# D times x moved from a diagonal matmul on TensorE to an add on VectorE, in a Mamba-2 block on eight cores

## What was changed

The diagonal matrix, its two matmuls in a block and its making on GpSimd are gone. VectorE takes each half of y out of PSUM with one scalar_tensor_tensor, yd = hs * D + y (D as a column of one number per partition, yd a new f32 tile), and then multiplies yd by the gate. `dve_y(oc - 1)` now stands ahead of `dve_xw(NOC + oc)` in VectorE's list, and the multiplication by norm_weight is a function of its own, `dve_yn`, behind it. In `dve_xw` Xw is made ahead of Xp, and Xp has its own semaphore, `xp_rd`. The waits for banks 4 and 5 go by `ydr` (y taken with D x). In `pe_y` the loops over k and j change places: all four chunks of head 0 come first, then all four of head 1, and the first matmul of each starts the sum.

```diff
@@ pe_xt
-        if q > 0:
+        if q > NOC:
+            t.wait_ge(xp_rd.h, xp_rd.at(q - 1))
+        elif q > 0:
             t.wait_ge(xw_rd.h, xw_rd.at(q - 1))
@@ pe_ds
             if c in (0, 4) and oc > 0:
-                t.wait_ge(ygr.h, ygr.at((oc - 1, c // 4)))
+                t.wait_ge(ydr.h, ydr.at((oc - 1, c // 4)))
@@ pe_y
-        t.wait_ge(dg_rd.h, dg_rd.at(oc))
+        t.wait_ge(xp_rd.h, xp_rd.at(NOC + oc))
...
         for half in range(2):
-            t.matmul(pb[4 + half][:, :], diag[oc % 2][:], hs_v[oc % 2][:, half * 512:(half + 1) * 512],
-                     start=True, stop=False)
-            for k in range(4):
-                c = half * 4 + k
-                for j in range(2):
+            for j in range(2):
+                for k in range(4):
+                    c = half * 4 + k
                     o = pb[4 + half][j * 64:(j + 1) * 64, k * 128:(k + 1) * 128]
                     t.matmul(o, Xp[oc % 2][:, c * 128 + j * 64: c * 128 + j * 64 + 64],
-                             E_v[j][:, c * 128:(c + 1) * 128], start=False, stop=False)
+                             E_v[j][:, c * 128:(c + 1) * 128], start=(k == 0), stop=False)
                     mm = t.matmul(o, Sbf[:, c * 128 + j * 64: c * 128 + j * 64 + 64],
                                   cea[j][:, c * 128:(c + 1) * 128], start=False, stop=(k == 3))
@@ dve_xw
-        if q >= NOC:
-            v.tensor_mul(by_head(Xp[q % 2]), by_head(pt6), heads(dt_own, oc))
         v.tensor_mul(by_head(Xw[q % 2]), by_head(pt6),
                      heads(w_own if q >= NOC else w_prev, oc)).then_inc(xw_rd.h, xw_rd.up(q))
+        if q >= NOC:
+            v.tensor_mul(by_head(Xp[q % 2]), by_head(pt6), heads(dt_own, oc)).then_inc(xp_rd.h, xp_rd.up(q))
@@ dve_y
             v.wait_ge(yf.h, yf.at((oc, half)))
+            if oc > 0:
+                v.wait_ge(ygr.h, ygr.at((oc - 1, half)))
+            v.scalar_tensor_tensor(yd[:, b], hs_v[oc % 2][:, b], dcol[:, oc:oc + 1], pb[4 + half][:, :],
+                                   ALU.mult, ALU.add).then_inc(ydr.h, ydr.up((oc, half)))
+        for half in range(2):
+            b = slice(half * 512, (half + 1) * 512)
             v.wait_ge(g_rd.h, g_rd.at((oc, half)))
+            v.wait_ge(ydr.h, ydr.at((oc, half)))
...
-            v.tensor_mul(yg[:, b], pb[4 + half][:, :], g_v[oc % 2][:, b]).then_inc(ygr.h, ygr.up((oc, half)))
+            v.tensor_mul(yg[:, b], yd[:, b], g_v[oc % 2][:, b]).then_inc(ygr.h, ygr.up((oc, half)))
+
+    def dve_yn(v, oc):
@@ dve
         for oc in range(NOC):
+            if oc > 0:
+                dve_y(v, oc - 1)
             dve_xw(v, NOC + oc)
             if oc > 0:
-                dve_y(v, oc - 1)
+                dve_yn(v, oc - 1)
@@ act_hs_silu
         if q >= NOC + 2:
-            s.wait_ge(yf.h, yf.at((q - NOC - 2, 1)))
+            s.wait_ge(ydr.h, ydr.at((q - NOC - 2, 1)))
@@ pool
-            pool_mix(g, oc)
```

More of the change, by code:

```diff
@@ L150, in build_nc @@
     Sbf = cv(AR3, 28672, T, BF16)
-    diag = [cv(AR3, 30720 + i * 256, 128, BF16) for i in range(2)]
+    yd = cv(AR4, 8192, T, F32)
     s0st = [cv(AR3, 31232 + i * 512, 128, F32) for i in range(2)]
@@ L248, in build_nc @@
     ea_ld = [sig(f"ea{i}_landed") for i in range(2)]
-    rlu, ex, mm_rd, ce_rd, dg_rd = (sig("relu_done"), sig("exp_ready"), sig("mix_ready"),
-                                    sig("cea_ready"), sig("diag_ready"))
+    rlu, ex, mm_rd, ce_rd = sig("relu_done"), sig("exp_ready"), sig("mix_ready"), sig("cea_ready")
     yf, g_rd, ygr, yn_rd = sig("y_filled"), sig("gate_ready"), sig("y_gated"), sig("y_ready")
+    xp_rd, ydr = sig("xp_ready"), sig("y_with_dx")
     sqr, ssf, rs_a = sig("squares_ready"), sig("sumsq_filled"), sig("rstd_act")
@@ L533, in pe_op_unit @@
         elif n == 0 and tt < 6:
-            t.wait_ge(ygr.h, ygr.at((NOC - 1, tt - 4)))
+            t.wait_ge(ydr.h, ydr.at((NOC - 1, tt - 4)))
         elif n == 0 and tt == 6:
-            t.wait_ge(xw_rd.h, xw_rd.at(2 * NOC - 1))
+            t.wait_ge(xp_rd.h, xp_rd.at(2 * NOC - 1))
         elif n == 0 and tt == 7:
@@ L856, in dve @@
         dve_y(v, NOC - 1)
+        dve_yn(v, NOC - 1)
         dve_outproj(v)
@@ L1266, in pool_halo @@
         g.tensor_copy(hbc[q % 2][:, 0:3], halo[:, oc * 3: oc * 3 + 3]).then_inc(hl_rd.h, hl_rd.up(oc))
[L1268 to L1273, removed]
     def pool(g):
```

## The program it belongs to

```python
proj = hidden_states @ in_proj_w.T
gate, hbc, dt = split(proj, [4096, 4096 + 4352])
hbc = silu(causal_conv4(hbc) + conv_b)
hs, Bm, Cm = split(hbc, [4096, 4096 + 128])       # 64 heads of 64, state of 128
dt = softplus(dt + dt_bias); A = -exp(A_log)
state = state * exp(dt * A) + (dt * x) outer B     # per token, per head
y = state @ C + D * hs                             # D: one number per head
y = y * silu(gate)
y = y * rsqrt(mean(y * y) + EPS) * norm_weight
return y @ out_proj_w.T
```

## The kernel as it stood

| | us |
|---|---|
| median of 3 runs | 2481.46 (2481.27 to 2481.59) |
| the profiled execution | 2480.82 |
| its span on the slowest core (core 6) | 2478.8 |
| spans of the other cores | 2471.8 to 2477.6 |
| TensorE busy in the span | 2398.3 (97%) |
| VectorE busy | 888.7 (36%) |
| ScalarE busy | 1095.3 (44%) |

### One profiled run, no edit

How to read it: one execution, slowest core, us unless ns; L and a number is a source line. 1 busy time by engine, 2 the same in 40 slices (tenths; PEclk the granted TensorE clock), 3 DMA queues, 4 the chain that set the end, 5 groups by cost and what they waited for, 6 DMA issues and landing times.

```text
span 2478.8 us, 35545 instructions; the slowest of 8 cores (2471.8 to 2478.8 us)
## 1 busy us (share of the span) xinstructions
PE 2398.3 (97%) x13120; PEld 1127.1 (45%) x13120; DVE 888.7 (36%) x1527; ACT 1095.3 (44%) x1512; POOL 211.4 (9%) x433
## 2 busy tenths in 40 slices
PE   4999999999999999998999999999999999999998
PEld 1455544444444444444444444444444444444443
DVE  1656667877877843374111111111111100101104
ACT  1445458888888840027333333333333333223220
POOL 1000011111111110000000000000000010100000
PEclk9999999999999999999999999999999999999999
DMA  9723467878877788435444434343434365656557
GB/s 152 116 51 70 80 124 154 164 161 154 166 152 158 165 177 168 79 82 144 73 80 72 82 70 83 71 83 70 84 68 85 68 107 97 143 86 145 106 99 254
DMA packets 93976, 281.60 MB, mean 114 GB/s; under 512 B 10864, under 2 KB 19312, under 8 KB 91760
## 3 DMA queue, kind: packets, MB, share of 16 engines
q0 software_dynamic: 51024, 177.56, 42.0%
q1 hardware_dynamic: 42784, 101.79, 15.4%
HBM read 431.28 MB, written 25.56 MB: 184 GB/s over the span
## 4 chain that ended last, share of the span: by engine, by line
PE 88%; DVE 5%; issue 3%; ACT 2%; DMA 1%; DVEq 0%; POOL 0%; ACTq 0%; POOLq 0%
PE pb L292 21%; PE pb L617 18%; PE pb L639 18%; PE pb L616 18%; PE pb L543 8%; DVE AR L766 2%; DVE AR L806 2%; DMA XT<-x_prev 1%; PE pb L410 1%; DVE AR L655 1%; PE pb L463 1%; PE pb L335 1%; PE pb L457 1%; PE pb L465 1%; PE pb L421 0%
## 5 line engine op out<-in xcount | busy, mean ns | idle before, releaser
L616 PE MATMUL pb<-AR 128*128 128x512 bf16 x1984 | 753.7, 380 | 3.0 <-ACT AR L1160 3.0
L617 PE MATMUL pb<-AR 128*128 128x512 bf16 x1984 | 754.1, 380 | 0.0
L292 PE MATMUL pb<-AR 128*128 128x512 bf16 x2048 | 458.4, 380 | 0.0
L1203 ACT ACTIVATE AR<-pb 128x512 bf16<-128x512 f32 x128 | 76.4, 597 | 571.6 <-PE pb L617 571.5
L616 PEld LDWEIGHTS pb<-AR 128*128 128x128 bf16 x1984 | 193.8, 98 | 238.5 <-issue 4.6
L617 PEld LDWEIGHTS pb<-AR 128*128 128x128 bf16 x1984 | 194.3, 98 | 234.2 <-issue 1.1
L292 PEld LDWEIGHTS pb<-AR 128*128 128x128 bf16 x2048 | 195.4, 98 | 220.6 <-issue 1.4
L655 DVE SCALAR_TENSOR_TENSOR AR<-AR,convw_sb 128x1024 f32<-128x1024 bf16 x192 | 246.6, 1284 | 104.4 <-ACT AR L1000 91.0
L1197 ACT ACTIVATE AR<-AR 128x2048 bf16<-128x2048 bf16 x64 | 121.8, 1909 | 258.4 <-DMA AR<-wd 258.4
L292 PE MATMUL pb<-XT,AR 128*128 128x512 bf16 x1024 | 228.4, 382 | 0.0
L639 PE MATMUL pb<-AR,XT 128*128 128x512 bf16 x1024 | 223.4, 381 | 3.8 <-ACT AR L1197 3.8
(11 more groups left out here) (164 smaller groups left out, 1882.7 us busy)
## 6 DMA issues: line engine op xcount, KB each, us to landing
AR<-whs POOLq DMA_DIRECT2D x64, 512.0 KB, 6.7
AR<-ab_dram SPq DMA_DIRECT2D x64, 512.0 KB, 5.4
AR<-wd POOLq DMA_DIRECT2D x64, 512.0 KB, 11.8
AR<-wg POOLq DMA_DIRECT2D x62, 512.0 KB, 5.8
AR<-wu POOLq DMA_DIRECT2D x62, 512.0 KB, 7.8
AR<-wgt POOLq DMA_DIRECT2D x32, 512.0 KB, 5.3
AR<-ea_dram SPq DMA_DIRECT2D x64, 256.0 KB, 5.7
AR<-wop POOLq DMA_DIRECT2D x32, 512.0 KB, 9.4
```

The lines of the kernel that those rows point to most:

```text
L292: mm = t.matmul(pb[bank][:, :], w[:, kc * 128:(kc + 1) * 128], x[:, kc * T + half * 512: kc * T + (half + 1) * 512], start=(kc == 0), stop ...
L616: t.matmul(gb[:, :], wg3[:, kc, :], xqT[jg][:, kc, :], start=(kc == 0), stop=(kc == NKC - 1))
L617: mm = t.matmul(ub[:, :], wu3[:, kc, :], xqT[jg][:, kc, :], start=(kc == 0), stop=(kc == NKC - 1))
L1203: s.activation(sgev[m % 4][:], pb[GB[pair_of(m)]][:, :], AF.Silu).then_inc(slu.h, slu.up(m))
```

## Forecast, written ahead of the run

TensorE was taken to bound the kernel, with late transposes setting the new period. 31 x (17.06 - 16.25) = 25.1, and 0.66 for the last `pe_y`, make 25.8 less than 2480.82: 2455.1, as a median 2455.7; range 2446 to 2477.

## Timing with the edit

Run time went down by 0.75%.

| | before | changed |
|---|---|---|
| runs compared, us | 2481.27 to 2482.06, median 2481.53 | 2461.46, 2462.90, 2464.79, median 2462.90 |
| ratio, 95% interval | | 0.9925 (0.9906 to 0.9945) |
| the profiled execution, us | 2480.82 | 2464.79 |
| its span on the slowest core (core 6 in both) | 2478.8 | 2463.1 |
| mean of the spans of the 8 cores | 2475.5 | 2456.6 |

The change makes the kernel 0.75% faster. The forecast was 2455.7: the right way and inside the range, but 7 us too fast.

A forecast was written before the change was run, and what follows sets the result against it.

The forecast's parts named there:

- the stall at `pe_ds`: TensorE's wait at L435 and its fifth matmul, about 0.43 us a block, gone once VectorE takes y early.
- The diagonal matmuls: Removing L457 from `pe_y` shortens it from 1.78 to 1.11 us, 0.66 less a block, if pairs stay.
- the way in and out: In `pe_y`, switching between full-width and half-width matmuls: 0.09 us extra going in, 0.15 going out, once a block.
- the pairs: L463 and L465 in `pe_y` still run two at once: 16 pairs in a row at steps of 0.056 us.
- the sign: `pe_y` from its first L463 to the first transpose takes about 1.0 us, with rows still in twos.
- the second rival: Matmuls in `pe_y` start in order, overlapping only at block borders: 29 steps, 1.84 us, period 16.69, 2470.1; chance 0.27 including variants.
- The chain over taps and SiLU: VectorE's taps, then SiLU of hs, make transposes 0.57 us late; the loop closes over two blocks, 32.51, period 16.25.
- VectorE's round: VectorE's work from taking y to the end of the taps: 13.96 plus 1.34 us; stated as 15.4, no bound.
- the hop from SiLU to the first transpose: Delay between ScalarE's SiLU of hs ending and TensorE's first transpose, estimated at about 0.15 us.
- The new operations: VectorE's two scalar_tensor_tensor a block that take y with D x: 0.67 us each, 1.34 together.
- The edges: First block's Xw comes 1.14 us earlier; at the end `pe_ss` waits 1.15 more for the square; they cancel.
- the fourth rival: In `pe_y`, one busy half no longer hides weight loads: steps above 0.063 us, 2502 to 2529; chance 0.09.

The follow-up runs named there:

- order alone: Kernel before with only VectorE's order changed (y ahead of Xw, Xw ahead of Xp, norm_weight behind), diagonal matmul kept: 2465.93 us, ratio 0.9945.
- groups of four: Changed kernel with `pe_y` in groups of four matmuls, two chunks of head 0, two of head 1, and again: 2455.61 us, one run.
- blocks of sixteen: Changed kernel with all sixteen `pe_y` matmuls of head 0 ahead of all sixteen of head 1: 2467.8 us, ratio 0.9952.

## Afterwards

### Why the prediction came out as it did

**VectorE's order and the stall at `pe_ds`: right.** The 0.43 is gone in the trace after, and order alone gives a period of 16.63, the 17.06 less 0.43 of the sum.

**The diagonal matmuls: the way in and out right, the pairs wrong.** This is the step that failed: I took 16 pairs, 1.11 us, because the trace showed one half of the array passing the other, and extended that from a distance of one matmul to eight. The measured distance is four: 20 steps, 1.41 from 0.09 ahead of L463 to the first transpose when nothing else holds it (543.32 - 0.09 to 544.64); from L463 on that is 1.32, where I had named about 1.0 as the sign. It was in the range as what lies between the forecast and the second rival, which had it too long: strict order would be 29 steps, and no run shows that. The Trainium skill's rule ("TensorE: Matmul & The Clock Gate", Part 3, "The mechanism", matmuls start in program order) is not what these traces show: in each order of loops that was run, matmuls of the other half start ahead of up to four that stand before them.

**The chain over taps and SiLU: right in mechanism; its length came out right because two misses cancel.** VectorE's round without a stall is 15.20 for 15.30 (the prediction's 15.4 for that round is no sum of its terms), and the hop from SiLU to the first transpose 0.25 for the estimated 0.15; with 0.18, 0.21 and 1.06 the chain is again 16.9. By the same sum with TensorE's 16.28, and 0.44 from the end of half 0 to transposes that nothing holds (544.20 to 544.64; 0.38 in the prediction), twice the period is (16.28 - 0.44) + 16.9 = 32.74, 16.37 a block; pairs of blocks without a stray stall are 16.28 and 16.45. The new operations (1.32 for 1.34) and the hop to VectorE (0.18 for 0.2) were sized well from their nearest rows.

**What was left out: VectorE's stray stalls.** Some blocks take 16.53 to 16.87, nearly always the same ones on all eight cores. They follow rounds of VectorE that are 0.09 to 0.36 over the 15.20, most of them with a stall of 0.17 to 0.46 in the recurrence or the taps that no engine's work explains. Between 380 and 888 us there are seven such stalls, at the same seven instructions and of the same size within 0.01 on each core, so they go with a place in VectorE's list and not with one core's data traffic. Such stalls are in the trace of before too, where 2.99 of idle time swallowed them. Now VectorE's chain has no slack, and they show: 16.43 in the mean in place of 16.37, 2 us over 31 blocks. What causes them was not tried and stays open.

**The edges: right in size, but a DMA moved them.** At the first block the way from VectorE's copy L773 to `pe_ds` was 2.96 before (361.21 to 364.17) and is 1.83 now (364.27 to 366.10): 1.13, for the 1.14 of the sum. But on core 6 the store that L773 waits for landed 3.1 later in this execution, and the first `pe_y` begins at 379.15, later than before (376.7); on the mean of the cores it begins 0.8 earlier. At the end `pe_ss` waits 3.63 for the square, 1.27 more for the 1.15 forecast.

The gap of 9.7 between 2455.1 and the profiled 2464.79 is thus: 31 x (16.43 - 16.25) = 5.6, of which the lost pairs are 31 x (16.37 - 16.25) = 3.7 and the stray stalls the rest; about 3.9 at the first block of this core; and some 0.5 at the end, less 0.3 in what lies around the span.

### What to carry to other kernels

- Where two halves of the array are used by turns, keep the turns short. Independent work of the other half was found only four matmuls ahead here, and a swap of two loops that computes the same cost 0.50 us of 17 a block.
- Work moved off the busiest engine lands on another's chain. What decides is where that engine's round begins: here the same move of work made a block 0.7 us longer with y taken behind the transposes, and 0.33 shorter with y taken ahead of them.
- When a chain closes over two iterations, what is taken off it shows by half until the busiest engine's own list binds; a wait removed from one step may stand at the next, where a later step needs a transfer that is issued behind the same ones.

### What the runs showed of the hardware

The two column halves of the array run on independently past waiting matmuls of the other half, and the distance was four matmuls with their weight loads in each order that was run: partner started with the first (groups of four), the fifth (blocks of eight) and the thirteenth (blocks of sixteen). Each matmul here has its weight load, so no run tells whether the limit counts matmuls or instructions. I had not expected a limit that sharp. One half alone goes on at a step of 0.056 us, as a full-width matmul of 128 columns does; the weight load stays hidden, so the fourth rival, a longer step, is out.
